# Issuing the score products of two neighbouring heads alternately into two PSUM banks

**Profiler page.** The page is one execution under the profiler, slowest core; times in us unless marked ns, Lnnn a source line. Parts: engine busy times, 40 slices in busy tenths (PEclk is TensorE's granted clock), DMA queues, the critical chain, the costliest instruction groups (busy, mean ns, idle before and its releaser), DMA issues.

```text
span 6303.5 us, 94216 instructions
## 1 busy us (share of the span) xinstructions
PE 5934.6 (94%) x31517; PEld 4010.1 (64%) x31517; DVE 2574.7 (41%) x7419; ACT 2534.6 (40%) x7985; POOL 245.7 (4%) x498
## 2 busy tenths in 40 slices
PE   5799999999999999999999999999999999999998
PEld 3466666666666666666666666666666666666666
DVE  4344443344443444443344444344444344444343
ACT  2244333343444444443343344444343344343442
POOL 0000000000000000000000000000000000000000
PEclk9588888888989888898888998888898888898988
DMA  5011111011110011111011111011111011111001
GB/s 124 9 38 42 42 42 36 10 40 42 42 42 29 16 40 42 42 42 40 5 40 42 42 42 39 10 36 42 42 42 41 5 39 42 42 42 41 15 29 42
DMA packets 243431, 233.38 MB, mean 37 GB/s; under 512 B 28108, under 2 KB 240244, under 8 KB 242900
## 3 DMA queue, kind: packets, MB, share of 16 engines
q1 hardware_dynamic: 239812, 224.99, 11.6%
q10 hardware_dynamic: 3136, 1.84, 0.1%
HBM read 84.22 MB, written 142.54 MB: 36 GB/s over the span
## 4 chain that ended last, share of the span: by engine, by line
PE 74%; issue 13%; DMA 5%; DVE 5%; ACT 2%; POOL 1%; SPq 0%; ACTq 0%; POOLq 0%; DVEq 0%
PE bank L1217 14%; PE bank L1304 13%; PE bank L1286 6%; PE bank L1232 6%; DMA rel_span<-arena 5%; PE bank L1354 4%; PE bank L1393 4%; PE bank L1404 3%; PE bank L1447 3%; PE bank L1448 2%; PE bank L1177 2%; PE bank L1239 2%; PE bank L1189 1%; PE bank L1289 1%; PE bank L1255 1%
## 5 line engine op out<-in xcount | busy, mean ns | idle before, releaser
L640 ACT ACTIVATE arena<-arena,nmax 128x165 f32<-128x165 f32 x2304 | 970.5, 424 | 323.1 <-DVE nmax L927 304.8
L1217 PE MATMUL bank<-arena 16*128 16x165 f32 (+1 forms) x4096 | 936.3, 418 | 0.0
L1304 PE MATMUL bank<-w,arena 128*110 128x256 f32 x3072 | 828.0, 407 | 0.0
L648 ACT COPY arena<-bank 128x384 f32<-128x384 f32 x768 | 366.0, 477 | 1056.6 <-PE bank L1232 957.8
L1286 PE MATMUL bank<-arena,w 128*128 128x330 f32 x2048 | 765.7, 502 | 1.1 <-ACT arena L660 0.6
L1217 PEld LDWEIGHTS bank<-arena 16*128 16x128 f32 (+1 forms) x4096 | 491.2, 197 | 424.2 <-issue 411.8
L920 DVE TENSOR_TENSOR arena<-bank,decay 128x495 f32<-128x495 f32 x512 | 345.2, 674 | 990.8 <-PE bank L1217 990.8
L1232 PE MATMUL bank<-ident,arena 128*128 128x128 f32 x2304 | 491.2, 331 | 159.7 <-ACT arena L648 75.3
L1304 PEld LDWEIGHTS bank<-w,arena 128*110 128x110 f32 x3072 | 519.2, 183 | 182.2 <-issue 54.5
L935 DVE TENSOR_TENSOR arena<-bank,arena 128x330 f32<-128x330 f32 x512 | 256.4, 501 | 860.1 <-ACT arena L660 860.1
L927 DVE TENSOR_REDUCE nmax<-arena 128x3 f32<-128x495 f32 x768 | 513.9, 669 | 26.4
(11 more groups left out here) (161 smaller groups left out, 6921.1 us busy)
## 6 DMA issues: line engine op xcount, KB each, us to landing
rel_span<-arena SPq DMA_DIRECT2D x256, 493.5 KB, 6.3
arena<-rel_span SPq DMA_DIRECT2D x512, 82.5 KB
arena<-rel_span SPq DMA_DIRECT2D x512, 23.8 KB
out<-resid SPq DMA_DIRECT2D x32, 330.0 KB
arena<-in_x SPq DMA_DIRECT2D x12, 576.0 KB, 8.0
h_in<-in_txt SPq DMA_DIRECT2D x32, 110.0 KB
h_in<-in_txt SPq DMA_DIRECT2D x32, 73.0 KB
patch_tokens<-arena SPq DMA_DIRECT2D x4, 576.0 KB, 3.6
```

The costliest lines, as they stand in the source:

```text
L640: last = nc.scalar.activation(prob[:, parity, s, u % 2 * SEQ:(u % 2 + 1) * SEQ], sc[:, u % 2, s, :], ACT.Exp, bias=nmax[:, u % 2, s:s + 1] ...
L648: nc.scalar.copy(ptm[:, u % 4, :], PT[:, 0:WIDE]).then_inc(pt_taken, 1)
L1217: last = mm(S_BANKS[h % 2][row:row + rows, s * SEQ:(s + 1) * SEQ], qT[32 * j:32 * j + HD, g, col:col + rows], kT[32 * j:32 * j + HD, g, a ...
L1304: i = mm(ACC[j // 2][0:TT, (j % 2) * D:(j % 2 + 1) * D], lhs(j), rhs, start=seq_start and j != 1, stop=last_, skip_group_check=True)
```

**Timings so far.**

- time, median of 3 runs: 6227.57 us (6191.24 to 6259.18)
- span of the profiled execution: 6303.5 us
- TensorE (PE) busy: 5934.6 us, 94%
- TensorE weight loads (PEld) busy: 4010.1 us, 64%
- VectorE (DVE) busy: 2574.7 us, 41%
- ScalarE (ACT) busy: 2534.6 us, 40%
- chain that ended last, shares: PE 74%, issue 13%, DMA 5%, DVE 5%, ACT 2%, POOL 1%

**Task.**

```python
q = x @ W_q                       # (b, 165, 256), 16 heads of 16
latent_kv = (k + v) @ W_down_kv   # 64 wide
k_rec = (latent_kv @ W_up_k).reshape(b, s, H, HD).transpose(0, 2, 1, 3)
...
scores = jnp.einsum('bhqd,bhkd->bhqk', qh, k_rec) / math.sqrt(d)
scores = scores * decay[None, None, :, :]
attn = jax.nn.softmax(scores, axis=-1)
out = jnp.einsum('bhqk,bhkd->bhqd', attn, v_rec)
```

**Change tried.**

`head_scores` is called for even heads only and issues the products of heads `h` and `h + 1` alternately: for each slot first the product of `h`, then that of `h + 1`, which lies in the next row group and goes to the other bank. The order of the slots is 0, 3, 1, 2. Before it, TensorE waits until VectorE has taken both banks (before: only the bank that is written next). Each head's `sc_done` is signalled at its last product. The scores of an odd head are thus issued one step earlier, ahead of the even head's transposes.

```diff
@@ head_scores
             def head_scores(n, h):
-                g, j = divmod(h, 4)
+
                 if h == 0:
                     pe.wait_ge(proj_act, at(pe, n * PACT + 10))
                 if h >= 2:
-                    pe.wait_ge(sc_taken, at(pe, n * UNITS + h - 1))
-                for s, row, col, rows, a in SLOTS:
-                    last = mm(S_BANKS[h % 2][row:row + rows, s * SEQ:(s + 1) * SEQ], qT[32 * j:32 * j + HD, g, col:col + rows],
-                              kT[32 * j:32 * j + HD, g, a * SEQ:(a + 1) * SEQ], start=True, stop=True, tile_position=(32 * j, row))
-                last.then_inc(sc_done, 1)
+                    pe.wait_ge(sc_taken, at(pe, n * UNITS + h))
+                for s, row, col, rows, a in (SLOTS[0], SLOTS[3], SLOTS[1], SLOTS[2]):
+                    for u in (h, h + 1):
+                        g, j = divmod(u, 4)
+                        last = mm(S_BANKS[u % 2][row:row + rows, s * SEQ:(s + 1) * SEQ], qT[32 * j:32 * j + HD, g, col:col + rows],
+                                  kT[32 * j:32 * j + HD, g, a * SEQ:(a + 1) * SEQ], start=True, stop=True, tile_position=(32 * j, row))
+                        if (s, row) == SLOTS[2][:2]:
+                            last.then_inc(sc_done, 1)
@@ latent_attention
-                    if h < HEADS:
+                    if h < HEADS and h % 2 == 0:
                         head_scores(n, h)
```

**Forecast.** The prediction took TensorE to bound the latent attention. About 450 us less for score products and 100 us back as waits gave a net gain of 350 us: 5870 us, between 5690 and 6080 us, with the clock left open.

**After the run.** The edit saved 6.4% of the run time.

| | before | after |
|---|---|---|
| time, median of 3 runs (us) | 6227.57 (6191.24 to 6259.18) | 5826.22 (5825.43 to 5828.89) |
| ratio | | 0.936, 95% interval 0.933 to 0.939 |
| span of the profiled execution (us) | 6303.5 | 5824.4 |
| mean granted clock in it | 0.865 | 0.896 |

The kernel is 6.4% faster, 401 us by the medians. These are the groups of the page of the changed kernel that answer to the earlier trace rows, with the transposes of the probabilities (L1235, L1232 before); TensorE's line of busy time stands first.

What follows compares the result with a forecast made beforehand.

Steps and rivals of the forecast that it cites:

- a pair of heads takes the time of one, and about 450 us go: Latent attention's score products: two heads' slots overlap fully, so half of 936.3 us goes, about 450 us with the existing overlap.
- 100 us return as waits: TensorE in latent attention: new waits cost 3 us per pair of images, 100 us in all.
- four waits of 0.6 us: Steps 3, 7, 9, 13, where no expert fills the gap: TensorE waits for ScalarE's copy and handshakes, 0.6 us each.
- one microsecond at step 2: At step 2 TensorE waits until both banks are free, costing about a microsecond.
- as much again behind the exponentials: Where transposes wait behind the exponentials, as much is lost as at step 2, about a microsecond.
- the clock stays open: Much of the latent attention runs at 1.2 GHz; denser work may lift the clock sooner, new waits may hold it down longer.
- The way to the other side: New waits among VectorE, ScalarE and TensorE eat the gain and keep the clock low longer: 6300 us; slower had chance 0.04.

**Why the prediction was right.**

**The main cause.** The kernel is 6.4% faster (5826.22 against 6227.57 us) because the f32 score products of two heads now run at the same time on different row groups of TensorE. At full clock two heads take 1.20 us; with everything kept but the row groups (both heads on the same 16 partitions) they took 2.02 us, and the kernel 6186 us. With the same paired issue and the same order of slots, but one head after the other, they took 2.36 us, and the kernel 6318 us. A smaller part of the gain is that products of one tile shape now stand together: the new order of the slots alone, in the old kernel, gave 3.4%. All in all the products' busy time went from 936.3 to 421.0 us: by about 122 us with the order (in paired issue), 102 us with the alternation within one row group, which saves further changes of tile shape, and 292 us with the second row group. This is a stage where TensorE sets the pace: issuing the overlapped products twice added 405 us of busy time and 534 us of time.

The Trainium skill, "TensorE: Matmul & The Clock Gate", part 3 on packing small matmuls, says that products in distinct row groups run concurrently, and gives a gain of 3.07 times for four of them. That they run concurrently agrees with this case's trace: with the row groups alone changed, 2.02 us became 1.20 us, 1.68 times for two. No run here has four.

**The step "a pair of heads takes the time of one, and about 450 us go".** It rested on one place of the old trace where two wide products of different heads took the time of one. The overlap is as complete as was said: 1.20 us for two heads against 1.18 us for one in the new slot order. The sum was too small (515 us), because it overlooked the other half of the edit, the order of the slots. In the old order (a wide product for 128 queries, two narrow ones for 64 each, a wide one) a head took 1.37 us; in wide, wide, narrow, narrow it took 1.18 us, and the old kernel with this order alone was 3.4% faster (busy time 936.3 to 828.7 us; 6125 against 6341 us in the same series). Once two heads overlap, half of those 108 us, about 54 us, is left to win by this estimate, which is nearly the 65 us that the sum lacked.

**The step "100 us return as waits".** The places were mostly right, the sum was too small: 174 us. The prediction's own terms, four waits of 0.6 us, one microsecond at step 2 and as much again behind the exponentials, make 4.4 us for a pair of images and 141 us in all, not the 3 us and 100 us that it wrote. Term by term:

- The waits of the transposes for ScalarE's copy are 130 new ones of 0.66 us, four in nearly every one of 32 pairs of images: 86 us. The estimate of 0.6 us was close.
- The wait for both banks at step 2 is 2.3 us and not one, 72.9 us in all. VectorE has the first head's multiplication and maximum and the second head's multiplication to do, 0.67 us each, but between them stand 12 small operations for the feed-forward's gates, 2.1 us. In the first pair of images, which has none there, the wait is 0.52 us. The prediction did not look at what else is in VectorE's queue.
- No new wait behind the exponentials shows in the latent attention. Instead a wait for the same copy in the mixture-of-attention, there in both kernels once in each pair, grew from 2.33 to 2.80 us on average, 15 us in all; why was not examined.

**The step "the clock stays open".** It was no part of the sum and turned out to be one: all other work of TensorE took 145 us less in the profiled execution, at a mean granted clock of 0.896 against 0.865. In the latent attention the clock falls to 1.2 GHz after the small products between two pairs of images in both kernels. It stayed there for 48 us in 12 of the 32 pairs before and for 20 to 31 us in most others; after the change, for 20 to 24 us in nearly all. Over the kernels of this case, the time at 1.2 GHz goes roughly along with the busy time of these products and the waits:

| kernel | products busy, us | transposes' wait for L648, us | at half clock, us |
|---|---|---|---|
| after | 421.0 | 176.1 | 1211 |
| both heads on one row group, other weights | 713.3 | 158.6 | 1426 |
| both heads on one row group | 712.7 | 174.0 | 1485 |
| old kernel, slot order alone | 828.7 | 73.3 | 1484 |
| products twice, overlapped | 826.0 | 172.1 | 1679 |
| heads one after the other | 814.6 | 169.9 | 1719 |
| before | 936.3 | 75.3 | 1702 |

(The last column is twice the part that the mean granted clock lacks to 1, times the span.) Products issued twice in overlapped form leave nearly as much time at half clock as the heads one after the other. That this is a cause and not only goes along was not isolated, and the column must be read coarsely: the old kernel, unchanged, had 1438 to 1848 us at half clock in 14 further executions (mean clocks 0.884 to 0.855). Only the changed kernel, at 1211 us, lies clearly outside that range.

**Why the total was near.** Forecast -450 + 100 = -350 us; measured in the profiles -515 + 174 - 145 = -486 us, and -401 us in the medians, because the kernel before was profiled 76 us above its median. The misses of the products and the clock on one side and of the waits on the other cancel in part, and that the total came so near is to this extent luck.

**Where the whole change stands.** By ratios to the old kernel: slot order alone 0.966; with the paired issue, heads one after the other, 1.010; with the alternation 0.936, and with the alternation but both heads on one row group 0.990. So the order gives 3.4%, pairing takes 4.6%, and alternation gives 7.4%: 2.0% without the second row group and 5.5% with it. Pairing costs 97 us in waits for the copy, and most of the rest goes with the clock (1484 to 1719 us at half clock). The first two ratios come from different chips, on which the old kernel took 6341 and 6239 us, so that the middle step is the least certain; the spans of the two profiles give 190 us for it.

**The way to the other side,** new waits that eat the gain and hold the clock down, is what the kernel with paired issue and the heads one after the other shows: 6318 us, 1% slower than before. It needs that the overlap fails.

**What to carry to other kernels.**

Where products have few contraction rows, issue those of different row groups next to each other, into different banks, with the same tile shape; look in the old trace for a place where two such products already meet, since it gives the size. Before that, try the free part: putting products of one tile shape together within a head gave 3.4% here without any new wait. Pairing takes work away from between steps that wait for another engine, and what then shows must be priced from all that stands in that engine's queue: here 0.66 us for each copy out of the bank, as forecast, but 2.3 us instead of 0.5 us at the place where 2.1 us of unrelated gate operations stood before the awaited multiplication. Moving those behind it was not tried.

**What the runs showed that was not expected.**

- A change of tile shape costs time. Within a head at full clock, four wide loads took 0.75 us next to each other but 2 x 0.47 us when the narrow slots stood between. A narrow slot followed by a wide one of another row group and bank did not overlap at all (0.43 us, as within a head), where two wide ones in the old kernel overlapped fully (0.85 us for four loads at half clock, in place of 2 x 0.84 us).
- One account, an estimate from these rows, fits every kernel. At full clock a turn (one wide slot, or two narrow ones side by side) takes 0.28 us, and a change to another tile shape, or to another line's products, adds 0.19 us after a wide slot (0.47 - 0.28) and 0.15 us after a narrow one (0.43 - 0.28). A pair of heads has six turns on one row group. With six changes that makes 2.74 us (old order, measured 2 x 1.37), with four 2.36 us (new order, one head after the other, measured 2.36) and with two 2.02 us (alternating on one row group, measured 2.02 to 2.03). With two row groups three turns and two changes are left, 1.18 us (measured 1.20). The prices are read from single heads, so that only the pairs that alternate test them.
- The second bank is not what helps by itself. Two heads on one row group took 2.02 to 2.03 us, with equal weights or with different ones, against 2.36 us for the heads one after the other, and the fewer changes of tile shape account for all of it. The matmuls of wide slots in one row group start 0.14 us apart whether they alternate between banks or not. The Trainium skill, "TensorEngine Tiling (Array Packing)", under its gotcha on PSUM pressure, asks for different banks for different row tiles; no run here has two row groups in one bank.
- The old kernel's time moves with its clock: in two series of seven runs, on two chips, 6198 to 6276 us at mean clocks of 0.884 to 0.871, and 6291 to 6372 us at 0.868 to 0.855. The changed kernel's three runs lay within 4 us (0.896 to 0.897). Differences of one per cent from single runs of the old kernel mean little.
